# Swapping the two bodies behind TensorE's runtime test in an eight-core transformer layer

**Profile.** How to read it: one execution, slowest core, us unless ns; L and a number is a source line. 1 busy time by engine, 2 the same in 40 slices (tenths; PEclk the granted TensorE clock), 3 DMA queues, 4 the chain that set the end, 5 groups by cost and what they waited for, 6 DMA issues and landing times.

```text
span 104.7 us, 2051 instructions; the slowest of 8 cores (102.7 to 104.7 us)
## 1 busy us (share of the span) xinstructions
PE 92.4 (88%) x716; PEld 87.0 (83%) x716; DVE 67.0 (64%) x155; ACT 63.5 (61%) x174; POOL 52.7 (50%) x84
## 2 busy tenths in 40 slices
PE   3999969899986998989999999999999999999500
PEld 3998858789965967979999988999999999999400
DVE  0445999998859760495898994826798819600400
ACT  1404528496853689899897725759853329549700
POOL 6842876819972330779399492650056607500300
PEclk9999999999999999999999999999999999999996
DMA  2968999993000000000000000000000110000030
GB/s 53 161 126 299 336 206 332 400 424 147 6 6 0 0 3 6 0 0 0 6 0 0 0 0 0 6 0 0 0 0 6 53 50 0 3 6 0 6 105 2
DMA packets 4173, 7.20 MB, mean 69 GB/s; under 512 B 448, under 2 KB 2624, under 8 KB 3904
## 3 DMA queue, kind: packets, MB, share of 16 engines
q1 hardware_dynamic: 3728, 6.76, 20.4%
q10 hardware_dynamic: 432, 0.27, 1.2%
HBM read 3.88 MB, written 0.52 MB: 42 GB/s over the span
## 4 chain that ended last, share of the span: by engine, by line
PE 58%; DVE 18%; DMA 7%; ACT 6%; issue 4%; SPq 1%; DVEq 0%; ACTq 0%
PE ps L991 12%; PE ps L993 11%; PE ps L865 10%; DMA rows_sb<-in_rows 7%; PE ps L972 6%; PE ps L1006 6%; DVE xn L735 2%; PE ps L952 2%; PE ps L942 2%; DVE root_t L342 2%; PE ps L953 2%; DVE h_act_lo L375 2%; DVE xn L361 1%; PE ps L906 1%; PE ps L853 1%
## 5 line engine op out<-in xcount | busy, mean ns | idle before, releaser
L647 ACT ACTIVATE h_act<-ps,columns_sb 128x256 f32<-128x256 f32 x32 | 13.2, 474 | 9.0 <-PE ps L993 9.0
L865 PE MATMUL ps<-ident,prods 128*128 128x128 f32 x128 | 16.4, 275 | 0.2
L991 PE MATMUL ps<-h_act_hi,h_hi 128*128 128x256 f32 x64 | 16.2, 288 | 0.3
L991 PE MATMUL ps<-gate_act_hi,h_hi 128*128 128x256 f32 x64 | 16.2, 287 | 0.0
L993 PE MATMUL ps<-h_act_lo,h_hi 128*128 128x256 f32 x64 | 15.7, 279 | 0.0
L993 PE MATMUL ps<-gate_act_lo,h_hi 128*128 128x256 f32 x64 | 15.7, 279 | 0.0
L865 PEld LDWEIGHTS ps<-ident,prods 128*128 128x128 f32 x128 | 14.3, 142 | 1.3 <-DVE prods L336 0.4
L853 PE MATMUL ps<-ident 128*128 128x128 f32 x78 | 13.1, 327 | 1.6 <-POOL ident L408 1.6
L853 PEld LDWEIGHTS ps<-ident 128*128 128x128 f32 x78 | 12.5, 241 | 1.8 <-POOL ident L408 1.6
L375 POOL TENSOR_TENSOR gate_act_lo<-gate_act,gate_act_hi 128x256 fp32r<-128x256 f32 x12 | 8.8, 749 | 8.8 <-ACT gate_act_hi L506 8.6
L991 PEld LDWEIGHTS ps<-h_act_hi,h_hi 128*128 128x128 f32 x64 | 12.0, 188 | 0.8 <-DVE h_act_lo L375 0.7
(11 more groups left out here) (122 smaller groups left out, 206.5 us busy)
## 6 DMA issues: line engine op xcount, KB each, us to landing
h_full<-in_h_t SPq DMA_DIRECT2D x2, 1024.0 KB, 14.2
h_hi<-h_full SPq DMA_DIRECT2D x2, 1024.0 KB, 6.9
f_full<-in_f_t SPq DMA_DIRECT2D x1, 512.0 KB, 9.6
f_hi<-f_full SPq DMA_DIRECT2D x1, 512.0 KB, 8.3
out<-x SPq DMA_DIRECT2D x3, 128.0 KB, 1.9
w_sb<-in_w SPq DMA_DIRECT2D x1, 320.0 KB, 8.7
xs<-in_x SPq DMA_DIRECT2D x2, 128.0 KB, 4.9
xs<-in_x ACTq DMA_DIRECT2D x2, 128.0 KB, 5.8
```

The costliest lines, as they stand in the source:

```text
L647: nc.scalar.activation(act_full[name][:, p % 2, j, :], bank(name, p, j)[:, 0:PTOK], ACT.Gelu, scale=scale[:, j:j + 1]).then_inc(full_ready ...
L865: last = nc.tensor.matmul(to, source[:, b * PT:(b + 1) * PT], ident[:, :], is_transpose=True, start=(b == 0), stop=(b == blocks - 1))
L991: nc.tensor.matmul(to, w_hi[what][:, w_at], act_hi[source][:, p % 2, k, :], start=(k == 0), stop=False)
```

**Old kernel.**

| what | value |
|---|---|
| time, three runs | 106.38, 106.40, 114.32 us; median 106.4 us |
| profiled execution: its own time | 106.54 us |
| profiled execution: span of the slowest core | 104.7 us (cores 102.7 to 104.7 us) |
| TensorE (PE) busy | 92.4 us, 88% of the span |
| VectorE (DVE) / ScalarE (ACT) / GpSimd (POOL) busy | 67.0 / 63.5 / 52.7 us |
| mean granted TensorE clock, slowest core | 0.992 of full speed |
| instruction queue q8 | 8 packets, 0.13 MB |
| instruction queue q14 | 5 packets, 0.04 MB |

**Reference program.**

```python
x = L0_attn_x                      # (16, 512, 128)
x = x + layernorm(attn_block(layernorm(x), Wq, Wk, Wv, lambda_params, g1, g2, g3, W1, W2))
x = x + layernorm(ffn(layernorm(x), w1_w, w1_s, ..., w3_w, w3_s))

def tlin(x, w, s):                 # weights w are drawn from -1, 0, 1
    return einsum('bsi,oi->bso', x, w) * s
def ffn(x, ...):                   # 128 -> 512 -> 512 -> 512 -> 128
    h = silu(tlin(x, w1_w, w1_s)) * tlin(x, w2_w, w2_s)
    h = gelu(tlin(h, h1_w, h1_s))
    h = gelu(tlin(h, h2_w, h2_s))
    return tlin(h, w3_w, w3_s)
```

**Patch.** The condition is inverted and the two bodies change places. In the program's order the general body now follows the test directly and the body without rests comes behind it. With weights without rests the branch is now taken over the general body to reach the body that runs, and that body's end falls through to what follows, where before it was entered by falling through and left by a jump over the general body. The instructions in both bodies, their order and all waits are unchanged, as are the programs of the other engines.

```diff
             pe.wait_ge(flag_ready, 1)
             rests = pe.value_load(has_rests[0:1, 0:1], min_val=0, max_val=1)
-            with pe.If(rests == 0):
+            with pe.If(rests != 0):
+                with_ffn(True)
+            with pe.Else():
                 with_ffn(False)
-            with pe.Else():
-                with_ffn(True)
```

**Predicted.** The prediction took TensorE to bound the kernel from the middle on, with the chain of waits deciding around the test. It summed 106.4 + 2.1 (stall) - 0.2 (end) = 108.3 us, range 106.6 to 110.2 us.

**After the run.** Run time went up by 3.7%.

| | before | after |
|---|---|---|
| median time | 106.4 us | 110.22 us (109.76 to 113.03) |
| ratio after/before | | 1.0371, 95% interval 1.0334 to 1.0409 |
| profiled execution: its own time | 106.54 us | 110.04 us |
| span of the slowest core | 104.7 us (core 2) | 108.3 us (core 6) |
| mean granted clock, slowest core | 0.992 | 0.961 |

The kernel became slower by 3.7%, just above the upper end of the range that was given.

The account below looks back on a forecast made before the run.

Parts of the forecast that it names:

- The direction and the mechanism at the test: At the test before the chosen body: the taken jump's target must be fetched, exposed there, and the delay passes to the end.
- the jump at the end had been hidden before: After TensorE's last matmul: the old jump's code fetch was hidden, as SyncE waited 4.2 us for the last stores.
- the size of the stall: At the test: a stall of 1.5 to 3 us, 2.1 us in the middle, from packet transfer and starting it.
- what the stall does to the clock: Behind the test: a longer idle that lowers the granted clock, or a second fetch, would bring 110 us; not in the sum.
- what the end gives back: At the kernel's end: at most about 0.2 us won back, SyncE's wait for TensorE's sequencer.

**Why the prediction was wrong in size.**

The main cause of the slowdown is the jump at the test, which now has to be taken over the whole general body: it keeps TensorE's sequencer for 4.0 us longer (the gap went from 0.47 to 4.44 us), in a place where every other engine waits for TensorE. With the same jump over only four matmuls, the rest of the general body being left out, the gap was 0.45 us and the kernel took 104.44 us, beside 106.06 us for the kernel before.

In the spans of the slowest cores, 104.7 and 108.3 us, the sum is: +4.0 us stall, +2.25 us half clock behind it, -2.7 us at the end, together +3.55 us of the +3.6 us measured. The end counts for much in it because the slowest core before was the one whose stores were latest. By the medians of the eight cores the terms are +3.9 us, +2.5 us and -1.8 us, for spans that grew from 103.4 to 107.8 us; there the half clock weighs more than the end.

- **The direction and the mechanism at the test held.** It was said that the jump moves from the end of the work into its middle, that its target must be fetched, that the fetch is exposed there and that all of it passes on to the end. A new packet of 16 KB on the code queue at 40.5 to 41 us and a gap with no semaphore behind it fit the first two, and the gap of 0.45 us without the far target confirms them. The passing on shows in the stretch from the FFN's first transposes to TensorE's last matmul, 50.95 us before and 50.86 us after. That the jump at the end had been hidden before did not hold, as the third step below shows. The Trainium skill, page "Runtime: NRT & Kernel Launch", section "Instruction fetch mechanics", says that a taken branch to a target outside the pages held on chip forces a fetch before execution can go on; by that rule the change had to cost time, and the traces agree, with 4 us for it.
- **The step that failed first: the size of the stall.** It was put at 2.1 us, within 1.5 to 3 us, from the 1.07 us in which one code packet moves and the 2.8 us of a small load. Measured were 4.0 us at the test, and 3.5 to 4.1 us where the same jump was made to stand alone at the end. In the kernel after, the target's packet took 20.8% of sixteen engines' half microsecond, 1.66 us, and began after 40.5 us, so it had landed between 42.2 and 42.7 us; the first matmul started another 1.4 to 1.9 us later, at 44.08 us, and no earlier row had shown that part. From the packet's own start and duration this last part was 1.6 to 1.8 us on all eight cores. The estimate allowed for a packet's transfer and for starting it, and not for the time between its landing and the first matmul; why that takes so long stays open. (The code packets before came 11 to 16 us apart, not 12 to 15 us as was said; the one at 97.59 us, 3.8 us after the one ahead of it, stands out all the same.)
- **The step that failed second: what the stall does to the clock.** The sum had nothing for it; it was named only as what would bring 110 us. TensorE's last matmul ahead of the test had ended at 39.63 us, its clock fell to half just ahead of 42 us and came back between 48 and 49 us, and the matmuls in between stand on the chain: the stretch from the body's first matmul to the transposes that open the FFN took 9.57 instead of 7.32 us. With four wide matmuls queued ahead of the test, busy for 3.60 us of the stall, the clock stayed at full, that stretch took 7.32 us again, and the kernel took 108.30 us, 1.0215 times the kernel before in place of 1.0371 times.
- **The step that failed third, with the opposite sign: what the end gives back.** It was put at 0.2 us at most, since SyncE's last wait for TensorE's sequencer is 0.2 us. That reading asked only whether TensorE was late. But the jump at the end also fetched code, and the second of its two packets, at 101.5 to 102 us, moved while the last stores were under way: nine of 432 store packets came after it, and SyncE waited 4.2 us for stores that land in 1.2 to 1.7 us otherwise. That packet stood in the trace before the change, and only the first had been read. The wait was written in the trace as one for the DMA, 4.2 us behind stores of 64 KB, and was taken as the normal price of a store. With the jump at the end made short in the old order the kernel took 104.80 us beside 106.06 us; with that jump whole but delayed behind the stores, SyncE waited 1.2 us for them.
- **The errors partly cancelled.** The forecast moved +1.9 us (2.1 - 0.2) and the time moved +3.8 us, with terms of 4.0, 2.25 and -2.7 us: two costs too small by 1.9 and 2.25 us, one gain too small by 2.5 us. With the stall alone corrected the sum would have been 110.2 us and looked right for a wrong reason.

What stays open: why the straggling packets wait for the code packet. On every core they start within 0.02 us of its end, which would fit one DMA engine serving both, but the rows give no engine for a packet; and on the slowest core they were already missing for 0.8 us before the code packet started (100.96 to 101.76 us). It also wasn't tried how far a target may lie before it costs: only four matmuls and the whole body were.

**What to carry to other kernels.**

A runtime branch is not priced by the branch but by where it lands: put the body that usually runs so that it is entered by falling through, and look at what follows it, for the far jump that is then taken at its end still costs. Here neither order was free: with all but four matmuls of the other body left out, either order ran about 1.5% faster than the kernel before. Where TensorE's sequencer must stall, wide matmuls queued ahead of the stall can keep its clock from falling as well: four of them were enough here, for a stall of 4 us. And a DMA wait that is long for its size (4.2 us for the stores here) is a question, not a constant: look at which other queues move in the same microseconds.

**What the runs showed of the hardware that was not expected.**

- A taken far jump costs 3.5 to 4.4 us, in two different places of the program (3.7 to 4.4 us more gap at the test, 3.5 to 4.1 us of waiting at the end), though the 16 KB behind it move in 0.9 to 2.1 us. A near one, over four matmuls, costs at most 0.13 us. The Trainium skill, page "Advanced Engine Details and Errata", section "Control Flow Timing", gives about 51 ns for a branch that is always taken and about 108 ns for a compare-and-branch; the near jump's gap of 0.45 us on one core and 0.58 to 0.60 us on seven, against 0.47 us without a taken jump, agrees with prices of that size, the far one does not.
- Behind a far jump the code queue moves a second packet 3.0 to 4.2 us after the first, about when execution goes on (on the slowest core at 40.5 to 41 us and then 44.5 to 45 us). Data moved by other queues at that moment can come late with it: SyncE waited 2.7 to 4.2 us for the last stores, and 1.2 to 1.3 us with a near jump in its place.
- How much the clock costs differed by core in one and the same execution: from the body's first matmul to the transposes that open the FFN core 6 needed 9.57 us, at half until 48 to 49 us; core 2 needed 8.96 us (43.20 to 52.16 us), back at full by 47 us; the extremes were core 5 with 8.74 us (43.35 to 52.09 us) and core 7 with 10.22 us (43.51 to 53.73 us). The idle gaps ahead of them were 4.44, 4.27, 4.22 and 4.17 us, so the length of the gap does not set the cost.
